# Splitting the sweep's weights inside the first pass, between the steps of its own softmax

## What was changed

`sweep_stage` gets a flag `split_here`, set for the first pass alone. `split_weights` is not called any more, so `ready` holds q, k, v and the split first columns only. The same four splitting instructions are issued inside the pass. ScalarE: split of the queries, high part of the keys' weights, own exponentials, high part of the values' weights, copy of the turned own probabilities. VectorE: split of the queries, own maximum, the two low parts, first context maximum.

On TensorE the order becomes: own scores, context scores of group 0, turning of the own probabilities, a wait for both low parts, the two matmuls on zeros (now into bank 2), keys of chunk 0, the own probabilities times `v`, values of chunk 0. VectorE copies that product into `acc` after the first context maximum, inside the first step. ScalarE's wait for `own_step` 3 stays where it was, ahead of its first step.

```diff
@@ TensorE
+            def weigh_own():
+                pe.wait_ge(c.sem("own_probsT_ready"), 1)
+                nc.tensor.matmul(ps[2], own_pT, own_v, start=True, stop=True).then_inc(c.sem("own_step"), 1)
+
             def step(b, g):
...
-                    if k == scores_at(g):
+                    if k == scores_at(g) and not (own_kT is not None and isinstance(g, int) and g == 0):
                         score(g)
 
                     wait_count(pe, c.sem("keys_copied"), n - 1)
                     project(b, g, k, 0, keys_bank[p]).then_inc(c.sem("keys_product"), 1)
+                    if own_kT is not None and isinstance(n, int) and n == 0:
+                        weigh_own()
...
                 last.then_inc(c.sem("own_step"), 1)
+                score(0)
                 pe.wait_ge(c.sem("own_probs_ready"), 1)
                 nc.tensor.transpose(ps[7][:, P:2 * P], own_p[:, :], core.ident).then_inc(c.sem("own_step"), 1)
-                pe.wait_ge(c.sem("own_probsT_ready"), 1)
-                nc.tensor.matmul(ps[2], own_pT, own_v, start=True, stop=True).then_inc(c.sem("own_step"), 1)
+            if split_here:
+                pe.wait_ge(c.sem("weights_low"), 2)
             for u in units:
-                u.done(nc.tensor.matmul(ps[7][:, 0:P], core.zeros[:, 0:P], core.zeros[:, 0:P], start=True, stop=True))
+                u.done(nc.tensor.matmul(ps[2 if split_here else 7][:, 0:P], core.zeros[:, 0:P], core.zeros[:, 0:P], start=True,
+                                     stop=True))
             over_sweep(pe, step)
@@ VectorE
                     if k == scores_at(g):
                         maximum(b, g)
+                        if own_kT is not None and isinstance(g, int) and g == 0:
+                            dve.wait_ge(c.sem("own_step"), 3)
+                            nc.vector.tensor_copy(acc[:, :], ps[2]).then_inc(c.sem("out_added"), 1)
+                            dve.wait_ge(c.sem("out_added"), 1)
...
             dve.sem_inc(c.sem("col_lo_ready"), PER)
-            if own_kT is not None:
-                dve.wait_ge(c.sem("own_step"), 3)
-                nc.vector.tensor_copy(acc[:, :], ps[2]).then_inc(c.sem("out_added"), 1)
-            else:
+            for which in range(2 if split_here else 0):
+                dve.wait_ge(c.sem("weights_high"), which + 1)
+                nc.vector.tensor_tensor(short(w[:, which, 1, :, :]), units[which].data, w[:, which, 0, :, :],
+                                        ALU.subtract).then_inc(c.sem("weights_low"), 1)
+            if own_kT is None:
                 dve.sem_inc(c.sem("out_added"), 1)
-            dve.wait_ge(c.sem("out_added"), 1)
+                dve.wait_ge(c.sem("out_added"), 1)
             over_sweep(dve, step)
@@ ScalarE
+            def weights_high(which):
+                units[which].wait_landed(act)
+                nc.scalar.copy(short(w[:, which, 0, :, :]), units[which].data).then_inc(c.sem("weights_high"), 1)
+
             if ahead == 0:
                 split_queries()
+            if split_here:
+                weights_high(0)
             if own_kT is not None:
                 act.wait_ge(c.sem("own_max_ready"), 1)
                 nc.scalar.activation(own_p[:, :], ps[7][:, 0:P], ACT.Exp, bias=neg[1][:, 0:1],
                                      accum_out=total[:, :]).then_inc(c.sem("own_probs_ready"), 1)
+            if split_here:
+                weights_high(1)
+            if own_kT is not None:
                 act.wait_ge(c.sem("own_step"), 2)
                 nc.scalar.copy(own_pT, ps[7][:, P:2 * P]).then_inc(c.sem("own_probsT_ready"), 1)
@@ l0_xattn
-        made += [cols_split, split_weights(core, units, w)]
+        made.append(cols_split)
         passed, stored = sweep_stage(core, made, parts, qT, units, NARROW, functools.partial(store_narrow_keys, core),
-                    core.narrow_values, own_kT=kT, own_v=v[:, :])
+                    core.narrow_values, own_kT=kT, own_v=v[:, :], split_here=True)
```

More of the change, by code:

```diff
@@ L757, in sweep_stage @@
 def sweep_stage(core, ready, parts, qT, units, heads, store, values_out, bias=None, own_kT=None, own_v=None, seen=None,
-                queries=None, turn_queries=None, choose=None, chosen=None, ahead=0):
+                queries=None, turn_queries=None, choose=None, chosen=None, ahead=0, split_here=False):
     nc, ps, c = core.nc, core.psum, core
```

## What the kernel has to compute

```
xn = layernorm(x)
q  = xn @ wq.T / sqrt(512);  k = xn @ wk.T;  v = xn @ wv.T
scores = [ q @ ctx.T (128 x 12544) , q @ k.T (128 x 128) ]
x = x + softmax(scores) @ [ ctx ; v ] @ wo.T
```

## The kernel as it stood

| what | value |
|---|---|
| median of 3 executions | 3092.64 us (3089.07 to 3093.55) |
| the profiled execution | 3092.7 us, of which the span of the core is 3091.0 us |
| mean granted clock of TensorE | 0.997 of full speed |
| TensorE busy | 3032.3 us, 98% of the span |
| VectorE, ScalarE, GpSimd busy | 70%, 57%, 26% |
| the pass that the change touches | from about 23 us to about 730 us of the span |

### Its profile

The page is one execution under the profiler, slowest core; times in us unless marked ns, Lnnn a source line. Parts: engine busy times, 40 slices in busy tenths (PEclk is TensorE's granted clock), DMA queues, the critical chain, the costliest instruction groups (busy, mean ns, idle before and its releaser), DMA issues.

```text
span 3091.0 us, 58371 instructions
## 1 busy us (share of the span) xinstructions
PE 3032.3 (98%) x20521; PEld 2468.7 (80%) x20521; DVE 2154.8 (70%) x3659; ACT 1750.7 (57%) x3146; POOL 818.6 (26%) x322
## 2 busy tenths in 40 slices
PE   7999999999999999999989999999999999999999
PEld 6888888888688888888758888888886588888854
DVE  5677676765488888888768888888885365555351
ACT  4455454543344444444247777777773199999622
POOL 4787787872043343333200000000000000000000
PEclk9999999999999999999999999999999999999999
DMA  7555555545676666666554444444443677777664
GB/s 278 180 202 184 188 202 180 206 169 206 226 210 183 197 188 186 200 186 194 161 178 114 120 106 110 114 120 112 104 108 109 222 178 187 187 187 187 192 219 155
DMA packets 471324, 535.58 MB, mean 173 GB/s; under 512 B 227552, under 2 KB 329952, under 8 KB 458272
## 3 DMA queue, kind: packets, MB, share of 16 engines
q1 hardware_dynamic: 471200, 533.99, 57.9%
HBM read 377.88 MB, written 156.01 MB: 173 GB/s over the span
## 4 chain that ended last, share of the span: by engine, by line
PE 94%; DVE 3%; ACT 1%; DMA 1%; issue 1%; POOL 0%; SPq 0%; DVEq 0%; ACTq 0%
PE banks L93 17%; PE banks L92 17%; PE banks L94 17%; PE banks L1721 9%; PE banks L2350 7%; PE banks L2364 6%; PE banks L1707 5%; PE banks L368 2%; PE banks L447 2%; PE banks L575 1%; PE banks L627 1%; PE banks L578 1%; PE banks L1732 1%; PE banks L914 1%; PE banks L405 0%
## 5 line engine op out<-in xcount | busy, mean ns | idle before, releaser
L945 POOL TENSOR_TENSOR rnorm<-sumsq,minus_half 128x32 f32<-128x32 f32 (+1 forms) x196 | 670.4, 3432 | 179.4 <-DVE sumsq L1002 169.2
L92 PE MATMUL banks<-w,col_parts 128*128 128x512 f32 x1568 | 612.9, 391 | 0.0
L94 PE MATMUL banks<-w,col_parts 128*128 128x512 f32 x1568 | 610.8, 390 | 0.0
L93 PE MATMUL banks<-w,col_parts 128*128 128x512 f32 x1568 | 610.4, 389 | 0.0
L278 POOL TENSOR_TENSOR norm_rstd<-norm_spread,minus_half 128x1 f32<-128x1 f32 x15 | 8.3, 555 | 1591.7 <-DVE norm_spread L251 1528.4
L2421 ACT ACTIVATE probs<-banks 128x1024 f32<-128x1024 f32 x392 | 400.3, 1026 | 21.4 <-PE banks L2350 1.7
L2400 DVE CAST keysT<-turned 64x2048 fp32r<-64x2048 f32 x196 | 239.3, 1221 | 175.2 <-PE banks L2364 172.1
L94 PEld LDWEIGHTS banks<-w,col_parts 128*128 128x128 f32 x1568 | 294.3, 188 | 61.6
L93 PEld LDWEIGHTS banks<-w,col_parts 128*128 128x128 f32 x1568 | 294.5, 188 | 59.9
L92 PEld LDWEIGHTS banks<-w,col_parts 128*128 128x128 f32 x1568 | 294.4, 188 | 59.7
L1721 PE MATMUL banks<-probsT,value_parts 128*128 128x512 f32 x1176 | 327.4, 410 | 0.0
(11 more groups left out here) (411 smaller groups left out, 5132.5 us busy)
## 6 DMA issues: line engine op xcount, KB each, us to landing
weight_ring<-in_weights SPq DMA_DIRECT2D x98, 1024.0 KB, 4.8
rows<-in_ctx_rows SPq DMA_DIRECT2D x196, 256.0 KB, 3.1
narrow_keys<-turned SPq DMA_DIRECT2D x98, 512.0 KB, 3.0
grouped_keys<-turned SPq DMA_DIRECT2D x392, 128.0 KB, 2.1
keysT<-grouped_keys SPq DMA_DIRECT2D x56, 896.0 KB, 6.5
turned<-narrow_keys SPq DMA_DIRECT2D x196, 256.0 KB, 4.0
raw_cols<-in_ctxT_chunks SPq DMA_DIRECT2D x194, 256.0 KB, 3.3
narrow_values<-values SPq DMA_DIRECT2D x98, 272.0 KB, 2.1
```

The costliest lines, as they stand in the source:

```text
L92: nc.tensor.matmul(out, short(sh), short(mh), start=start, stop=False)
L93: nc.tensor.matmul(out, short(sh), short(ml), start=False, stop=False)
L94: return nc.tensor.matmul(out, short(sl), short(mh), start=False, stop=stop)
L945: nc.gpsimd.tensor_tensor(rnorm[p][:, :], sumsq[p][:, :], core.minus_half[:, 0:heads], ALU.pow).then_inc(c.sem("rnorm_ready"), 1)
```

## Expected

TensorE's single stream of matmuls bounds the kernel, so an earlier start moves the end. Keys 10.1 us earlier less 0.9 for the own product gives 9.2: 3092.7 to 3083.5 us, range 3079.5 to 3088.0.

## Timing with the edit

New time over old: 0.9975, so close to no change.

Over eight executions of each kernel the changed one takes 3081.85 us (3079.41 to 3084.94) and the one before 3090.57 (3087.0 to 3093.73): a ratio of 0.9975, 95% interval 0.9965 to 0.9985, that is 4.6 to 10.8 us faster. Run again beside other kernels, the same code gave 0.9966 (0.9952 to 0.9979). The forecast was 9.2 us less, 3083.5.

What follows compares the result with a forecast made beforehand.

Steps and rivals of the forecast that it cites:

- The sum: Start of first pass: keys of chunk 0 at 30.8 instead of 40.90 us, less 0.9 for own product, net 9.2.
- the weights' chain: Weight splits before the first keys: ScalarE's high parts longest, values' low part ends 30.22, keys' low part costs nothing.
- how the gain divides: Of the net 9.2 us, about half (5.8) the earlier start; the rest softmax steps beside the scores and higher clock.
- Rival 1: Clock falls before own scores; keys 1.2 to 4.7 us later, time 3085.5 taken; chance 0.15 together with rival 2.
- the idle stretch ends early: Argument against rival 1: TensorE's new idle stretch ends at 23.06 us, before the 24 to 26 window, still at 1.00.
- Rival 2: Loads push the second weight, or held-back chunk 0 costs a group 0 wait: 1 us each; 0.15 with rival 1.
- the lag of chunk 0: Group 0: chunk 0's square and GpSimd's first power about 1.1 us later against TensorE's stream; 0.3 remains; cost nothing.
- The idle stretch of GpSimd: Group 0, before GpSimd's five later powers: 0.81 us idle, expected to take most of the 1.1 us lag.

Runs made afterwards that it cites:

- delay: Changed kernel with 48 more matmuls on zeros between the wait for the weights and the first keys; 1.0034 of the kernel before.
- the order alone: Kernel before with only the new TensorE order, weights still split ahead of the pass; 0.9992 of the kernel before (0.9983 to 1.0001).
- split_only: Changed kernel with weights split inside the pass, but own softmax and product with v finished before the context scores; 0.9993 of the kernel before.
- best2: Changed kernel with separate waits for the two low parts, no matmuls on zeros, fewer waits for v and own product; 0.9967 of the kernel before.
- hold_more: Changed kernel with two more 1.9 us ScalarE copies between own product and first step; pass ended 4.6 us later in one execution, timing not compared.
- split_clock: split_only with three matmuls on zeros in each of TensorE's two pauses; 0.9980 of the kernel before (0.9971 to 0.9989).

## Looking back

### Why the prediction held, and where its steps did not

**The sum.** Forecast: keys 7.9 us after the copy of v (30.8 - 22.91), own product 0.87, net 9.2. Measured: 7.65, 0.86, net 9.3 in the trace and 8.7 between the medians. Own scores 1.13 (1.1 forecast), first own exponentials 2.50 after the copy (2.63), scores at full clock, turning and zeros under or just behind the weights: these steps stood. That the start carries over to the end, the premise behind the whole sum, is shown by delay.

**Failed: the weights' chain.** The prediction had "ScalarE carries the longest chain" and gave the low part of the keys' weights no cost. In the trace VectorE's two low parts run back to back (4.50 us in one row), so it is the first of them that holds up the second; ScalarE's second high part was done at 26.99, before it was needed. In this trace successive ScalarE instructions overlap by about 0.1 us (22.41 + 0.62 = 23.03, but the next starts at 22.94), which moved the engine that comes last. That the end still came out within 0.2 us (7.13 after the copy against 7.31) is luck, since both chains happen to be that close.

**Failed: how the gain divides.** The prediction put "about half" down to the earlier start and the rest to overlap and clock, as if they were parts that add. The start itself moved as forecast (own scores 0.26 us after the copy of v instead of 5.98, 5.7 earlier). But the two edits don't add: the order alone gives 2.8, the split alone 3.9, both 9.3. On top of the split, the order is thus worth 9.3 - 3.9 = 5.4 us, and with the pauses filled by other means only 9.3 - 6.8 = 2.5, about what it gives alone. The 2.9 between them is the clock: the split alone opens pauses in which it falls, and the context scores, moved ahead, fill them.

**Rival 1, the clock.** It didn't happen in the changed kernel. TensorE filled 2.00 of the window from 24 to 26 us after the change and kept its clock, and 0.42 of it in split_only, whose clock fell in the next one. The Trainium skill (TensorE: Matmul & The Clock Gate, What's actually happening) says that the throttled clock is the default and that activity releases it; the two traces agree. But the argument that I gave against the rival, that the idle stretch ends early, would have spared split_only too; what decided was the work in the stretch behind it.

**Rival 2, the loads.** In the changed kernel ScalarE's second high part starts at 25.09 without a wait. best2 asks for the units sooner. There ScalarE waits for the first unit until 21.23 and starts on the second at 23.73, 0.15 us after its instruction before, with no wait marked. So the second unit landed at most 2.50 us behind the first, against 2.46 before (near 22.04, and 24.50): SyncE's rows and columns, issued earlier, did not push it. They waited themselves: the first row load took 11.9 us to land in the changed kernel, issued at 22.39, against 6.4 before, issued at 28.84. The Trainium skill (DMA: Bandwidth & Descriptors, Queues, rings and completion order) has it that each DMA engine takes descriptors in ring order, with which these rows agree.

**Failed: the lag of chunk 0.** The forecast was 1.1 us at the start, of which 0.3 would remain. GpSimd's first power came 36.65 - 29.89 = 6.76 after the first keys, against 4.56 before (45.46 and 40.90 in its timeline); less the own product that is a lag of 1.3, and all of it was left at the end of the group. VectorE's last columns were done 0.84 us before the next scores, against 2.13 before and 1.8 by the forecast:

```profile
73.03 0.69 DVE L971 TENSOR_TENSOR col_parts<-raw_cols,col_parts 128x512 fp32r<-128x512 f32 x1 [1.09 <-ACT col_parts L1117]
```

```profile
74.56 0.36 PE L92 MATMUL banks<-col_parts,q_parts 128*128 128x448 f32 x1
```

The idle stretch of GpSimd that I meant to spend on it moved on by one power (0.59 us at 53.96). It cost nothing, as forecast, but with less than half the slack; hold_more shows what lies behind it.

### What to carry to other kernels

Take a wait apart by what each of its readers needs: here the first reader of the split weights stood 12 us behind the wait for them. When a wait is removed ahead of a chain of short steps, put long independent work of TensorE between these steps; otherwise the pauses cost twice, once as idle time and once through the clock of the work behind them. And price two edits together when one fills the holes that the other opens.

### What the runs showed that I had not expected

Two pauses of 1.6 us with a single turning between them went ahead of a fall of the clock from 2.4 to 1.2 GHz in split_only (none in split_clock, where they were filled), and the matmuls behind them then took 3.2 us longer; in hold_more, waits of 2.7 us cost 4.6. And a gain about as small as the noise is seen better in a trace, counted from a mark that both kernels share, than in eleven timed runs: the 2.8 and 3.9 us stand out there, while both timed intervals reach 1. The mark has its own error, though, which has to be known (up to 1.4 us for the 3.9), and one trace is one execution.
